# Idle matrix products in three more places of a four-stage kernel: the last two tiles of a scan, the end of a combine, the start of an attention

## Chip, core and metric

The kernel runs on one core of one Trainium2 chip. The metric is the time of one execution on the device in microseconds (us). The engines are named as the profile names them: PE is TensorE (matrix products; PEld are its weight loads), DVE is VectorE, ACT is ScalarE, POOL is GpSimd, SP is SyncE, which issues DMAs.

## What is computed

The input x has 2 sequences of 2048 tokens with 128 features, in float32. Four residual layers follow one another, each on a layer norm of x:

```python
x = x + ssm(layernorm(x))         # state-space block: projection, 4-tap convolution, scan over the tokens, output projection
x = x + soft_moe(layernorm(x))    # 16 experts with 64 slots each; softmax over tokens in, softmax over slots out
x = x + lin_attn(layernorm(x))    # causal linear attention, 16 heads of 8 features
x = x + soft_moe(layernorm(x))    # the same weights once more
```

## The kernel before, in words

One program runs four stages behind one another, and all engines meet at a border between two stages (line 2155). A stage is one function; in it each engine has its own list of work, and semaphores order the lists against each other. Nothing is reordered at run time: on each engine, instructions stand in the order in which the code writes them.

**The scan** (`ssm_scan`) works through 16 tiles of 128 tokens, both sequences at once. The function `periods` writes the list of an engine: a plan is a sequence of pieces, each with an "ahead", and body i of the plan issues each piece for tile i + ahead if that tile exists. For a tile, PE transposes the convolved x (`x_transpose`, L1524), multiplies with the carried state (`from_state`, L1534), forms the products within the tile (`within`, L1546), adds the tile to the state (`increment`, L1554), transposes the gated result (`y_transpose`, L1563) and projects it out (`project_out`, L1572). The last piece belongs to the tile one body earlier. Between these pieces stand other engines: `within` is read by DVE (ssm_y), whose result PE transposes; DVE (ssm_st, then ssm_gd, L1810) and POOL (ssm_gt, L1693) work on that; `project_out` waits for `gt_ready`, and the next `within` waits for `x_added`, which DVE sets after it has added the projected tile to x (L1745). While the scan is in full swing PE also projects later tiles (ZB, CB, XB, lines 72 to 74) between these pieces. For the last two tiles there are no later tiles left, and these projections drop out. The last work of the stage is DVE's statistics of x (L1752).

**The mixture of experts** (`moe`, stage 2 and stage 4) begins with 16 idle products of 256 columns (`keep_busy(16)`, L970), then transposes the tokens (L406) and looks for the maxima of the logits (L948). It ends with `Combine`, whose last products are those of line 711; DVE then scales and adds them to x and takes statistics (L773). An idle product multiplies operands that are at hand and writes into a PSUM bank whose content nobody reads any more.

**The attention** (`linear_attention`, stage 3) has 32 steps of one tile of one sequence each. It too begins with 16 idle products of 256 columns (L1962). While they run, DVE and ACT turn the statistics into scales, and ACT normalises the first tiles. The first pieces of PE are a transposition of x (L1905), the projection to q, k and v (L1911), a transposition of q (L1919), `increment` (L1925) and three triangular sums (`add_up`, L1944). ACT and DVE make the features of q and k from the projection (DVE L2053), POOL multiplies k with v (`products`, L2026), the triangular sums read that product, and DVE reads the sums (L2063). The projection for step 2 stands on PE behind the three sums for step 0.

The idle products before the change are these lines, once in `moe` and once, with another bank, in the attention:

```python
def keep_busy(times):
    for _ in range(times):
        nc.tensor.matmul(AG[1][:, 0:2 * P], c.seh[:, 0:P], c.seh[:, 0:2 * P], start=True, stop=True)
```

Of the kernel before, what the change touches and what calls it, by code (L numbers as in the profile page):

```python
# [10 lines left out]
P = 128  # L11
# [33 lines left out]
def periods(eng, plan, steps, start=2, unroll=2):  # L45

    aheads = [ahead for piece, ahead in plan]

    def body(r, q):
        for piece, ahead in plan:
            if not isinstance(r, int) or 0 <= 2 * r + q + ahead < steps:
                piece(r, q + ahead)

    first = 2 * start // unroll
    end = (steps - unroll - max(aheads)) // unroll + 1
    for i in range(-max(aheads), unroll * first):  # L60
        body(0, i)
    with eng.Fori(first, end) as r:
        for q in range(unroll):
            body(r if unroll == 2 else unroll // 2 * r, q)
    for i in range(unroll * end, steps - min(aheads)):
        body(0, i)
# [766 lines left out]
def moe(nc, c, name, store=False):  # L833
# [5 lines left out]
    with ExitStack() as ctx:  # L839
# [6 lines left out]
        def pb(what):  # L846
            return ctx.enter_context(nc.psum_tensor(f"{name}_{what}", [P, 512], F32))
# [18 lines left out]
        MB = [pb(f"M{i}") for i in range(2)]  # L866
# [56 lines left out]
        def _(pe):  # L923
# [136 lines left out]
            def between(j):  # L1060
                def piece():
                    if -1 <= j <= 1:
                        (total, spread_inverse, fold)[j + 1](NP - 1)
                    if j == 1:
                        pe.wait_ge(slots_low, NP - 1)
                    if j == 2:
                        pe.wait_ge(slots_low, NP)
                return piece
# [4 lines left out]
            for j in range(-1, SB + 1):  # L1073
                if j == SB:
                    combine.on_tensor(pe, -combine.LEAD, 1 - combine.LEAD, experts, first_row, unit_row)
                experts.on_tensor(pe, j, slots_ready, banks_free, between(j))
            combine.on_tensor(pe, 1 - combine.LEAD, combine.STEPS, experts, first_row, unit_row)

        @block.vector
        def _(dve):  # L1080
# [344 lines left out]
def ssm_scan(nc, c, name, xT, dt_half, a, ecum, etot):  # L1425


    with ExitStack() as ctx:
        def sem(what):
            return nc.alloc_semaphore(f"{name}_{what}")  # L1430
# [30 lines left out]
        xs_ready, bc_ready, zt_ready, tap_ready = sem("xs_ready"), sem("bc_ready"), sem("zt_ready"), sem("tap_ready")  # L1461
        th_ready, dd_ready, bt_ready = sem("th_ready"), sem("dd_ready"), sem("bt_ready")
        gm_ready, xt_ready, xw_ready, x_added = sem("gm_ready"), sem("xt_ready"), sem("xw_ready"), sem("x_added")
# [5 lines left out]
        CBf = CB[:, :, :, :].rearrange("p n b t -> p (n b t)")  # L1469
        ew_in, ew_hi, ew_split = [sem("ew_in0"), sem("ew_in1")], sem("ew_hi"), sem("ew_split")  # L1470
        K = TILES
# [9 lines left out]
        def at(r, q):  # L1481
            return 2 * r + q, q % 2

        @block.tensor
        def _(pe):
            def project(bank, col, frees, done):
# [80 lines left out]
            def project_out(r, q):  # L1567
                k, pp = at(r, q)
                pe.wait_ge(gt_ready, k + 1)
                for b in range(BATCH):  # L1570
                    for n in range(2):
                        last = nc.tensor.matmul(YB[:, b * P:(b + 1) * P], gt[:, n, b, :], c.woutT[:, n, :],  # L1572
                                                start=(n == 0), stop=(n == 1))
                last.then_inc(out_done, 1)

            pe.wait_ge(zeroed, 2)
            periods(pe, ((x_transpose, 0), (from_state, 0), (project_out, -1), (decay, 1), (within, 0), (products, 1),
                         (increment, 0), (project(ZB, 0, (zg_ready,), z_proj), 2), (y_transpose, 0),
                         (project(CB, 2 * CH, (bc_ready, gm_ready, bt_ready), bc_proj), 2),
                         (project(XB, CH, (xg_ready,), x_proj), 2)), K)  # L1580
# [255 lines left out]
def linear_attention(nc, c):  # L1836
# [4 lines left out]
    with ExitStack() as ctx:  # L1841
# [56 lines left out]
        @block.tensor  # L1898
        def _(pe):
            def x_transpose(r, q):  # L1900
                i, t, b = at(r, q)
                pe.wait_ge(xn_ready, i + 1)
                wait(pe, xT_ready, i)
                wait(pe, qT_ready, i - 2)
                nc.tensor.transpose(XB[:, 0:P], xn[:, b, :], c.ident[:, :]).then_inc(x_transposed, 1)  # L1905

            def project(r, q):
                i, t, b = at(r, q)
                pe.wait_ge(xT_ready, i + 1)
                wait(pe, qk_ready, i)  # L1910
                nc.tensor.matmul(QB[:, 0:3 * DM], xT[:, b, :], c.wqkvT[:, :], start=True, stop=True)\  # L1911
                    .then_inc(qkv_done, 1)

            def q_transpose(r, q):
                i, t, b = at(r, q)
                pe.wait_ge(qk_ready, i + 1)
                wait(pe, qT_ready, i)
                pe.wait_ge(xT_ready, min(i + 2, STEPS) if isinstance(i, int) else i + 2)
                nc.tensor.transpose(QT, qk[:, b, 0:DM], c.ident[:, :]).then_inc(q_transposed, 1)  # L1919

            def increment(r, q):
                i, t, b = at(r, q)
                pe.wait_ge(v_ready, i + 1)
                wait(pe, inc_masked, i)
                nc.tensor.matmul(IB[:, b * HE:(b + 1) * HE], qk[:, b, DM:2 * DM], vx[:, b, :, :],  # L1925
                                 start=isinstance(i, int) and i == 0, stop=isinstance(i, int) and i >= STEPS - 2,
                                 skip_group_check=True).then_inc(inc_done, 1)

            def from_state(r, q):
                i, t, b = at(r, q)  # L1930
                pe.wait_ge(qT_ready, i + 1)
                wait(pe, inc_masked, i - 1)
                wait(pe, o_ready, i)
                nc.tensor.matmul(NB[:, 0:HE], qT[:, q % 4, :], st[:, b, before_tile(q), :], start=True, stop=True)\
                    .then_inc(inter_done, 1)

            def add_up(n):
                def piece(r, q):
                    i, t, b = at(r, q)
                    if n == 0:  # L1940
                        pe.wait_ge(kv_ready, i + 1)
                    wait(pe, w_ready, PARTS * (i - 1) + n + 1)
                    lo, hi = (h * AE * AD for h in HEADS[n])
                    nc.tensor.matmul(CUM[n][:, 0:hi - lo], c.upto[:, :], kv[:, b, lo:hi], start=True, stop=True)\  # L1944
                        .then_inc(cum_done, 1)
                return piece

            def o_transpose(r, q):
                i, t, b = at(r, q)
                pe.wait_ge(o_ready, i + 1)  # L1950
                wait(pe, x_added, i)
                nc.tensor.transpose(OB[:, 0:P], o[:, b, :], c.ident[:, :]).then_inc(o_transposed, 1)

            def project_out(r, q):
                i, t, b = at(r, q)
                pe.wait_ge(oT_ready, i + 1)
                nc.tensor.matmul(OB[:, P:2 * P], oT[:, b, :], c.waoT[:, :], start=True, stop=True).then_inc(out_done, 1)

            def keep_busy(times):

                for _ in range(times):
                    nc.tensor.matmul(OB[:, 0:2 * P], c.seh[:, 0:P], c.seh[:, 0:2 * P], start=True, stop=True)  # L1962

            keep_busy(16)
            pe.wait_ge(zeroed, 2)
            periods(pe, ((o_transpose, -2), (add_up(0), 1), (project_out, -2), (add_up(1), 1), (x_transpose, 4),
                         (add_up(2), 1), (q_transpose, 2), (project, 3), (increment, 2), (from_state, 0)),
                    STEPS, unroll=4)

        @block.scalar  # L1970
# [216 lines left out]
```

## Time and profile before

| what | value |
|---|---|
| time, median of three runs | 913.96 us |
| the three runs | 913.83, 913.96 and 917.26 us |
| time of the profiled execution | 917.07 us |
| its span, first to last instruction | 915.4 us |
| mean granted clock of PE over the span | 0.964 |
| busy: PE, DVE, ACT, POOL | 829.0, 649.9, 601.1, 445.0 us |

The span runs from the first to the last recorded instruction; the 1.7 us between span and time lie around it. A busy time is a sum over all stages, which have different limits. "PEclk" is the share of PE's full clock that the chip granted in a stretch: 1.00 is the level of 2.4 GHz, 0.50 that of 1.2 GHz.

### The profile page before, as it was taken

The numbers are of one execution on the slowest core, as the hardware profiler recorded it, in microseconds if no ns is written. First come the engines' busy times: TensorE is split into PE (matmuls) and PEld (weight loads), VectorE is DVE, ScalarE is ACT, GpSimd is POOL, SyncE is SP. The second block draws the span as 40 slices with busy tenths as digits, with TensorE's granted clock in tenths as the row PEclk, the third lists the DMA queues.
The fourth block names the chain that finished last, engine by engine and source line by source line (L and its number), as shares of the span: only waits on it lengthen the run. The fifth ranks groups of instructions, "written<-read, shape, count | busy, mean of one in ns | idle before, by whom it ended". The sixth has DMA issues, their size and how long they took to land. (4 is left out here: it accounts for less than half of the span.)

```text
span 915.4 us, 17996 instructions
## 1 busy us (share of the span) xinstructions
PE 829.0 (91%) x5819; PEld 536.5 (59%) x5819; DVE 649.9 (71%) x1573; ACT 601.1 (66%) x1324; POOL 445.0 (49%) x371
## 2 busy tenths in 40 slices
PE   2759999998789999989999799999789999989998
PEld 2538777776534444666667466665334444766665
DVE  5746777776476666478786499999766575578774
ACT  2756766666337667788888454543347667888887
POOL 2127888888583222332222398989573222322222
PEclk9869999999699999999999799999899999999999
DMA  5010111111000000000000000000000000000001
GB/s 152 1 34 18 37 50 37 34 34 35 1 1 1 1 1 1 2 1 2 2 1 1 1 1 0 0 0 0 1 1 1 1 1 1 2 1 25 24 19 30
DMA packets 18557, 12.74 MB, mean 14 GB/s; under 512 B 3204, under 2 KB 17976, under 8 KB 18488
## 3 DMA queue, kind: packets, MB, share of 16 engines
q1 hardware_dynamic: 15784, 9.23, 3.5%
q0 software_dynamic: 544, 2.10, 0.7%
q8 instruction: 39, 0.64, 0.3%
q10 hardware_dynamic: 2160, 0.53, 0.3%
q14 instruction: 30, 0.25, 0.1%
HBM read 9.76 MB, written 2.10 MB: 13 GB/s over the span
## 5 line engine op out<-in xcount | busy, mean ns | idle before, releaser
L820 POOL TENSOR_TENSOR moe_el<-moe_e,moe_eh 128x512 f16<-128x512 f32 x42 | 48.6, 1158 | 158.4 <-ACT moe_e L804 158.4
L1230 POOL TENSOR_TENSOR moe_el<-moe_e,moe_eh 128x512 f16<-128x512 f32 x42 | 48.6, 1156 | 154.4 <-ACT moe_e L1175 154.4
L1084 DVE TENSOR_REDUCE moe_mx<-moe_M 128x1 f32<-128x512 f32 x128 | 82.9, 685 | 35.2 <-PE moe_M L948 35.2
L801 ACT ACTIVATE moe_eh<-moe_L,sc 128x512 f16<-128x512 f32 x128 | 87.9, 687 | 26.8 <-PE moe_L L681 25.7
L1172 ACT ACTIVATE moe_eh<-moe_L 128x512 f16<-128x512 f32 x128 | 76.3, 596 | 33.6 <-PE moe_L L938 33.6
L748 DVE TENSOR_REDUCE moe_comb_mx<-moe_M 128x1 f32<-128x512 f32 x112 | 75.6, 684 | 13.9 <-PE moe_M L656 13.9
L1944 PE MATMUL att_CUM<-att_kv,upto 128*128 128x360 f32 (+1 forms) x192 | 79.4, 509 | 0.9 <-POOL att_kv L2026 0.3
L1102 DVE TENSOR_TENSOR moe_el<-moe_L,moe_eh 128x512 f16<-128x512 f32 x86 | 58.2, 683 | 30.8 <-ACT moe_L L1178 30.8
L2026 POOL TENSOR_TENSOR att_kv<-att_qk,att_vx 128x1152 f32<-128x1152 f32 x32 | 69.6, 2174 | 20.8 <-DVE att_qk L2053 18.3
L736 DVE TENSOR_TENSOR moe_el<-moe_L,moe_eh 128x512 f16<-128x512 f32 x86 | 59.1, 688 | 28.5 <-ACT moe_L L808 28.3
L808 ACT ACTIVATE moe_L<-moe_L,sc 128x512 f32<-128x512 f32 x86 | 56.9, 662 | 2.8
L703 PE MATMUL moe_A<-moe_eo,moe_eh 128*128 128x129 f16 x320 | 53.4, 220 | 0.0
L994 PE MATMUL moe_A<-moe_el,moe_xh 128*128 128x512 f16 x128 | 48.6, 380 | 5.2 <-DVE moe_el L1102 3.7
L705 PE MATMUL moe_A<-moe_eo,moe_eh 128*128 128x128 f16 x320 | 53.3, 218 | 0.0
L1178 ACT ACTIVATE moe_L<-moe_L 128x512 f32<-128x512 f32 x86 | 50.1, 582 | 2.7
L936 PE MATMUL moe_L<-seD,moe_xT 128*128 128x512 f16 x128 | 48.5, 379 | 1.8 <-DVE moe_xT L415 1.8
L1668 POOL TENSOR_TENSOR ssm_pr<-ssm_dd,ssm_gm 128x1024 f32<-128x1024 f32 x16 | 37.9, 2366 | 24.2 <-DVE ssm_gm L1784 24.2
L1759 DVE SCALAR_TENSOR_TENSOR ssm_XB<-ssm_xs,convw,ssm_XB 128x256 f32<-128x256 f32 x96 | 42.1, 485 | 10.0 <-ACT ssm_XB L1595 8.9
L2063 DVE TENSOR_TENSOR att_w<-att_CUM,att_qk 128x360 f32<-128x360 f32 (+1 forms) x96 | 47.4, 548 | 2.2 <-issue 1.1
L991 PE MATMUL moe_A<-moe_eh,moe_xh 128*128 128x512 f16 x128 | 48.6, 379 | 0.0
L679 PE MATMUL moe_L<-moe_xT,seD 128*128 128x512 f16 x128 | 48.5, 379 | 0.0
L681 PE MATMUL moe_L<-moe_xT,seD 128*128 128x512 f16 x128 | 48.5, 379 | 0.0
(349 smaller groups left out, 2570.2 us busy)
## 6 DMA issues: line engine op xcount, KB each, us to landing
x_res<-in_x_dram POOLq DMA_DIRECT2D x2, 1024.0 KB, 11.2
ssm_ew<-in_Wg SPq DMA_DIRECT2D x16, 128.0 KB, 2.1
ssm_ew<-in_Wu SPq DMA_DIRECT2D x16, 128.0 KB, 2.2
ssm_ew<-in_Wd SPq DMA_DIRECT2D x16, 128.0 KB, 2.2
out<-x_res SPq DMA_DIRECT2D x16, 128.0 KB, 1.8
se_nat<-in_slot_embeds ACTq DMA_DIRECT2D x1, 512.0 KB, 4.9
wp_nat<-in_in_proj_w SPq DMA_DIRECT2D x1, 384.0 KB
wout_nat<-in_out_proj_w SPq DMA_DIRECT2D x1, 128.0 KB
```

Source lines behind the costliest of these rows:

```text
L703: nc.tensor.matmul(out, self.eh[:, r, tok], eo[:, b, k, DM:2 * DM + 1], start=(k == 0 and q == 0), stop=False, skip_group_check=True)
L705: nc.tensor.matmul(out[:, 0:P], self.eh[:, r, tok], eo[:, b, k, 0:DM], start=False, stop=False, skip_group_check=True)
L736: self.nc.vector.tensor_tensor(self.el[:, n % self.RING, :], self.LB[n % self.BANKS][:, :], self.eh[:, n % self.RING, :], ALU.subtract).th ...
L748: nc.vector.tensor_reduce(self.mx[:, s, h:h + 1], self.MB[i % 2][:, :], AX.X, ALU.max).then_inc(self.maxed, 1)
L801: nc.scalar.activation(self.eh[:, r, :], bank[:, :], ACT.Exp, bias=c.sc[:, k:k + 1]).then_inc(self.exp_hi, 1)
L808: nc.scalar.activation(bank[:, :], bank[:, :], ACT.Exp, bias=c.sc[:, k:k + 1]).then_inc(self.exp_done, 1)
L1084: last = nc.vector.tensor_reduce(mx[:, j, c4:c4 + 1], MB[i % 2][:, :], AX.X, ALU.max).then_inc(maxed, 1)
L1102: nc.vector.tensor_tensor(el[:, n % RING, :], LB[n % BANKS][:, :], eh[:, n % RING, :], ALU.subtract)\
L1172: nc.scalar.activation(eh[:, n % RING, :], LB[n % BANKS][:, :], ACT.Exp).then_inc(exp_hi, 1)
L1178: nc.scalar.activation(LB[n % BANKS][:, :], LB[n % BANKS][:, :], ACT.Exp).then_inc(exp_done, 1)
L1944: nc.tensor.matmul(CUM[n][:, 0:hi - lo], c.upto[:, :], kv[:, b, lo:hi], start=True, stop=True)\
L2026: nc.gpsimd.tensor_tensor(kv[:, b, :].rearrange("p (h e d) -> p h e d", h=AH, e=AE), k, v, ALU.mult)\
```

## The change

The change adds idle products in four places and edits nothing else. In the scan, a new piece `keep_busy` is issued once each: 5 products of 512 columns behind `from_state` of the last tile, 8 behind its `y_transpose`, 7 behind the last `project_out`. They write the bank CB, and wait until its last readers are done. Behind the last product of the combine stand 9 products of 512 columns, in the first mixture of experts only. The attention starts with 28 idle products of 256 columns in place of 16, and a new piece `warm` adds 6 more in each of three places: behind the first transposition of x, behind the first projection and behind the second.

```diff
@@ moe, tensor
             combine.on_tensor(pe, 1 - combine.LEAD, combine.STEPS, experts, first_row, unit_row)
+            if not store:
+                for _ in range(9):
+                    nc.tensor.matmul(MB[0][:, :], c.seh[:, 0:P], c.seh[:, 0:512], start=True, stop=True)
@@ ssm_scan
+        def once(tile, work):
+
+            def piece(r, q):
+                if isinstance(r, int) and 2 * r + q == tile:
+                    work()
+            return piece
@@ ssm_scan, tensor
+            def keep_busy(times):
+
+                def work():
+                    for free in (bc_ready, gm_ready, bt_ready):
+                        pe.wait_ge(free, K)
+                    for _ in range(times):
+                        nc.tensor.matmul(CBf, c.wph[:, 0:P], c.wph[:, 0:512], start=True, stop=True)
+                return work
+
             pe.wait_ge(zeroed, 2)
-            periods(pe, ((x_transpose, 0), (from_state, 0), (project_out, -1), (decay, 1), (within, 0), (products, 1),
+            periods(pe, ((once(K - 1, keep_busy(8)), -1), (x_transpose, 0), (from_state, 0), (once(K - 1, keep_busy(5)), 0),
+                         (project_out, -1), (once(K - 1, keep_busy(7)), -1), (decay, 1), (within, 0), (products, 1),
@@ linear_attention, tensor
-            keep_busy(16)
+            def warm(r, q):
+                if isinstance(r, int) and 0 <= 2 * r + q < 3:
+                    keep_busy(6)
+
+            keep_busy(28)
             pe.wait_ge(zeroed, 2)
             periods(pe, ((o_transpose, -2), (add_up(0), 1), (project_out, -2), (add_up(1), 1), (x_transpose, 4),
-                         (add_up(2), 1), (q_transpose, 2), (project, 3), (increment, 2), (from_state, 0)),
+                         (add_up(2), 1), (q_transpose, 2), (project, 3), (warm, 4), (increment, 2), (from_state, 0)),
                     STEPS, unroll=4)
```

On PE, the end of the scan stands like this before the change (line, operation, what it writes and reads, its form and how often; ssm_TB, GB and YB are the banks of the pieces named above):

```order
L1524 MATMUL ssm_TB<-ident,ssm_xg 128x128 x4
L1534 MATMUL ssm_GB<-ssm_st,ssm_bc 128x256 x2
L1572 MATMUL ssm_YB<-woutT,ssm_gt 128x128 x4
L1546 MATMUL ssm_YB<-ssm_xt,ssm_pr 128x64 x8
L1554 MATMUL ssm_TB<-ssm_xw,ssm_bt 128x256 x2
L1563 MATMUL ssm_YB<-ident,ssm_y 128x128 x4
L1572 MATMUL ssm_YB<-woutT,ssm_gt 128x128 x4
```

The same place on PE with the change (the lines are numbered 10 higher here, and line 1592 is the new piece):

```order
L1534 MATMUL ssm_TB<-ident,ssm_xg 128x128 x4
L1544 MATMUL ssm_GB<-ssm_st,ssm_bc 128x256 x2
L1592 MATMUL ssm_CB<-wph 128x512 x5
L1582 MATMUL ssm_YB<-woutT,ssm_gt 128x128 x4
L1556 MATMUL ssm_YB<-ssm_xt,ssm_pr 128x64 x8
L1564 MATMUL ssm_TB<-ssm_xw,ssm_bt 128x256 x2
L1573 MATMUL ssm_YB<-ident,ssm_y 128x128 x4
L1592 MATMUL ssm_CB<-wph 128x512 x8
L1582 MATMUL ssm_YB<-woutT,ssm_gt 128x128 x4
L1592 MATMUL ssm_CB<-wph 128x512 x7
```

No product of the scan has moved against another; 5 and 8 idle products stand ahead of the two last output projections, and 7 stand between the last one and the border.

On PE, the border from the combine to the attention, and the attention's first pieces, with the change (line 1080 and line 1982 are idle products; line 1925 is the transposition of x, 1931 the projection, 1939 the transposition of q, 1945 `increment`):

```order
L711 MATMUL moe_L<-moe_eo,moe_el 128x129 x2
L1080 MATMUL moe_M<-seh 128x512 x9
L839 UNCONDITIONAL_BRANCH
L1918 UNCONDITIONAL_BRANCH
L1982 MATMUL att_OB<-seh 128x256 x28
L1925 MATMUL att_XB<-ident,att_xn 128x128
L1982 MATMUL att_OB<-seh 128x256 x6
L1925 MATMUL att_XB<-ident,att_xn 128x128
L1931 MATMUL att_QB<-wqkvT,att_xT 128x384
L1982 MATMUL att_OB<-seh 128x256 x6
L1925 MATMUL att_XB<-ident,att_xn 128x128
L1939 MATMUL att_XB<-ident,att_qk 128x128
```

Before, the 9 are missing, the 28 are 16, and the two transpositions of x follow one another directly; the order of the other pieces is the same.

## Rows read from the trace of the kernel before

**Rows 1.** The profile's page: span, and granted clock in 40 equal slices of it.

```profile
span 915.4 us, 17996 instructions
...
PEclk9869999999699999999999799999899999999999
```

**Rows 2.** Stretches: from:to, length, busy time (count) of each engine, granted clock, DMA.

```profile
225.70:229.10 3.40, 1.56 (x12) 1.40 (x12) 0.42 (x1) 1.49 (x8) 3.40 (x3) 1.00 0.00 0
229.10:246.20 17.10, 12.25 (x52) 9.47 (x51) 7.87 (x29) 5.00 (x10) 6.92 (x9) 0.50 0.00 1
502.20:505.60 3.40, 1.39 (x20) 1.04 (x19) 2.87 (x11) 0.05 (x1) 0.00 (x0) 1.00 0.02 7
505.60:519.20 13.60, 10.42 (x30) 5.70 (x31) 3.82 (x17) 7.82 (x19) 4.11 (x4) 0.50 0.00 0
```

**Rows 3.** Timeline, scan's last tile and border: start, length, instruction, count, [idle before <-releaser].

```profile
226.93 1.16 PE L1572 MATMUL ssm_YB<-woutT,ssm_gt 128*128 128x128 f32 x8 [1.54 <-POOL ssm_gt L1693]
...
228.70 3.28 PE L1546 MATMUL ssm_YB<-ssm_xt,ssm_pr 128*128 128x64 f32 x16 [0.61 <-DVE x_res L1745]
...
231.77 2.02 PE L1554 MATMUL ssm_TB<-ssm_xw,ssm_bt 128*128 128x256 f32 x4
...
234.69 0.87 DVE L1810 SCALAR_TENSOR_TENSOR ssm_gd<-ssm_xg,dcol,ssm_YB 128x256 f32<-128x256 f32 x2
...
236.95 2.08 PE L1572 MATMUL ssm_YB<-woutT,ssm_gt 128*128 128x128 f32 x8 [2.30 <-POOL ssm_gt L1693]
...
239.52 0.49 DVE L1752 BATCH_NORM_STATS2 st<-x_res 128x6 f32<-128x128 f32 x2
...
241.20 3.57 PE L970 MATMUL moe_A<-seh 128*128 128x256 f16 x16 [2.17 <-PEq L2155]
```

**Rows 4.** Timeline, the same pieces of the tile before, PE alone.

```profile
219.35 1.90 PE L1546 MATMUL ssm_YB<-ssm_xt,ssm_pr 128*128 128x64 f32 x16
...
221.80 1.03 PE L1554 MATMUL ssm_TB<-ssm_xw,ssm_bt 128*128 128x256 f32 x4
```

**Rows 5.** Timeline of PE, start of both mixtures of experts.

```profile
247.82 0.38 PE L948 MATMUL moe_M<-moe_xT,seZ 128*128 128x512 f16 x1
...
649.46 3.31 PE L970 MATMUL moe_A<-seh 128*128 128x256 f16 x16 [1.64 <-PEq L2155]
...
656.08 0.38 PE L948 MATMUL moe_M<-moe_xT,seZ 128*128 128x512 f16 x1
```

**Rows 6.** Timeline, border from combine to attention.

```profile
503.38 0.28 PE L711 MATMUL moe_L<-moe_eo,moe_el 128*128 128x129 f16 x2
...
504.81 0.86 DVE L773 BATCH_NORM_STATS2 st<-x_res 128x6 f32<-128x128 f32 x4
...
506.86 3.57 PE L1962 MATMUL att_OB<-seh 128*128 128x256 f16 x16 [3.20 <-PEq L2155]
```

**Rows 7.** Timeline, the attention's first pieces on PE, and POOL's second product.

```profile
510.47 0.45 PE L1905 MATMUL att_XB<-ident,att_xn 128*128 128x128 f32 x1
...
511.60 1.49 PE L1911 MATMUL att_QB<-wqkvT,att_xT 128*128 128x384 f32 x2
...
515.00 1.49 PE L1911 MATMUL att_QB<-wqkvT,att_xT 128*128 128x384 f32 x2
...
516.98 2.70 PE L1944 MATMUL att_CUM<-att_kv,upto 128*128 128x432 f32 x4
...
518.12 2.17 POOL L2026 TENSOR_TENSOR att_kv<-att_qk,att_vx 128x1152 f32<-128x1152 f32 x1 [1.20 <-DVE att_qk L2053]
...
520.34 0.81 PE L1911 MATMUL att_QB<-wqkvT,att_xT 128*128 128x384 f32 x2
...
521.24 1.49 PE L1944 MATMUL att_CUM<-att_kv,upto 128*128 128x432 f32 x4
```

**Rows 8.** Timeline, products of 512 columns in f16 behind one another.

```profile
260.80 0.38 PE L936 MATMUL moe_L<-seD,moe_xT 128*128 128x512 f16 x1 [0.91 <-DVE moe_xT L415]
261.02 0.38 PE L937 MATMUL moe_L<-selD,moe_xT 128*128 128x512 f16 x1
```

## The prediction

> **What bounds the kernel now.** I read the page first for the granted clock. Of forty slices of 22.9 us (915.4 / 40) five show less than 9 tenths [rows 1]; the reader is to see the 6 in the eleventh (229 to 252 us) and the 7 in the twenty-third (503 to 526), which lie at the edits. Stretches show them sharply: PE runs at half its clock from 229.1 to 246.2 us, which is the last tile of the scan, the border and the start of the mixture of experts, and from 505.6 to 519.2, which is the border behind the combine and the first steps of the attention [rows 2]. Before the first fall PE had been busy for 1.56 of 3.40 us, before the second for 1.39 of 3.40 [rows 2]; the rest of both stretches it waited. The half clock is 0.50 in the column, the 1.2 GHz level; full is the 2.4 GHz level.
>
> Next I read the timeline where the clock is low, and asked which pieces of PE end a wait there. In the last tile there is one chain: `within` on PE, DVE, `increment` on PE, DVE's update of the state and gating, POOL's gate, the last output projection on PE, DVE's residual and statistics [rows 3]. PE stands idle for 2.30 us ahead of the output projection [rows 3], so the chain runs through all engines, and a slower PE piece in it is late by its whole excess. The same holds at the start of the attention, where everything follows from a few projections [rows 7]. The rest of the kernel runs at full clock or is not touched by an edit.
>
> **The scan's last tile, if the clock stays up.** The same pieces of the tile before, at full clock, give the durations. `within` takes 1.90 us [rows 4] in place of 3.28 [rows 3]; from 228.70 it ends at 230.60 and not at 231.98. `increment` begins 0.21 us before that end (231.77 against 231.98) and takes 1.03 us [rows 4] in place of 2.02 [rows 3]: it ends at 231.42 and not at 233.79. DVE begins its gating 0.90 us behind that (234.69 - 233.79), so at 232.32, and takes 0.87; from its end to the output projection there are 1.39 us of POOL and hand-over (236.95 - 235.56). The projection starts at 234.58, 2.37 us earlier. It takes 1.16 us, as the one before it did at full clock, in place of 2.08 [rows 3], and ends at 235.74 in place of 239.03: 3.29 us earlier. DVE's last two pieces take 0.98 us (240.01 - 239.03), so DVE ends at 236.72 in place of 240.01.
>
> **What the idle products cost there.** Products of 512 columns follow each other every 0.22 us at full clock [rows 8]. Five take 1.1 us and stand where PE is idle for 1.54 us [rows 3]: hidden, with 0.4 us to spare. Eight take 1.76 us and begin at about 232.3, when the transposition that DVE's gating waits for is done; they end at 234.1, ahead of the 234.58 at which the projection's input comes: hidden by 0.5 us. Seven take 1.54 us behind the last projection, to 237.28, and DVE ends at 236.72. Next on PE is the border, where everybody waits for everybody; in the trace the next stage's first product came 1.19 us behind DVE's last piece (241.20 - 240.01) [rows 3] and at the next border again 1.19 us (506.86 - 505.67) [rows 6], and no row shows PE as the last at a border of this kind. So the cost lies between 0 (PE passes the border without waiting for its own results) and 0.56 us. I take 0.56, the dear end, since both borders seen followed the latest engine at the same distance. Sum for the scan: -3.29 + 0.56 = -2.7 us.
>
> **The start of the mixture of experts** begins earlier and gains nothing more. Its first idle product and its first product for the maxima lie 6.62 us apart (247.82 - 241.20) [rows 3, 5]; in stage 4 they lie 6.62 us apart too (656.08 - 649.46) [rows 5], though its sixteen idle products took 3.31 us and not 3.57 [rows 3, 5], as the clock rose earlier in them. ACT and DVE set this stretch. A bound on the other side stands under the rivals.
>
> **The border to the attention.** PE's last real product ends at 503.66, DVE's last piece at 505.67 [rows 6]. Nine idle products of 0.22 us end at 505.64: hidden by 0.03 us, so 0, and at most a tenth of a microsecond. PE is then idle for 1.2 us at the border and not for 3.20 [rows 6]. I take it that the clock stays up. Sixteen idle products took 3.57 us at half clock, 0.22 each [rows 6]; 28 at full clock take half of that each, 3.1 us, from 506.86 to 509.96, and the first transposition starts at 510.47 [rows 7]: hidden by 0.5 us.
>
> **The attention's first pieces, if the clock stays up.** The first projection ends at 513.09 now (511.60 + 1.49) [rows 7]. With the change, six idle products (0.66 us) follow the first transposition; they end at about 511.3, and the second transposition, which went ahead of the projection at 511.36, starts there. The projection starts at about 511.4 and takes 0.81 us, as at full clock [rows 7]: it ends at 512.2, 0.9 us earlier. The next six run while ACT and DVE make the features, in a stretch of 1.91 us until the second projection (515.00 - 513.09) [rows 7], and the last six fall into the wait for POOL's product: both hidden. POOL's first product and the first triangular sum follow from the first projection, so they too are 0.9 us earlier. The sums of step 0 take 2.70 us in their first four records at half clock and 1.49 us at full [rows 7]: 1.2 us less, and the third projection stands behind them on PE. It starts 0.9 + 1.2 = 2.1 us earlier than 520.34 [rows 7]. From there on, both are at full clock, and the shift stays. POOL's second product, at 518.12 [rows 7], depends on the second projection, which is itself 0.68 us shorter (1.49 - 0.81): 0.9 + 0.68 = 1.6 us earlier. So the gain is 1.6 us if POOL sets what follows and 2.1 if PE does. I take 2.1, as the features for POOL's third product come out of the third projection.
>
> **Sum.** -2.7 - 2.1 = -4.8 us against the profiled execution's own 917.07: 912.3. That execution lies 3.1 us above the median of the three runs shown, 913.96, and two of those three lie at 913.8 to 914.0. They are not in the trace, and they may have lost less to the clock than the profiled one. The median therefore moves by less than the sum, -1.7 us, which is 0.2%. About 0.5% (4.6 us) is what a measurement of this kernel can tell from no change.
>
> The Trainium skill, "TensorE: Matmul & The Clock Gate", part 1, says that the point at which the clock switches varies between executions of one kernel. No row of this one trace can show that; the three times are 3.4 us apart. By it the shorter executions may have had the clock up where this one lost it. The row alone gives 912.3 us for an execution like the profiled one; a median over executions that had nothing to lose would be that of the second rival, 914.7 us.
>
> **Rivals.** First, the shorter executions carry these losses as well, and differ elsewhere, say in the first tiles of the scan, where the second and third slices show a low clock too [rows 1]. Then 913.96 - 4.8 = 909.2 us. For it speaks that the low clock at the start lies ahead of every edit; against it, that a loss of 3.29 us in the scan is nearly the difference between the two groups of times.
>
> Second, the shorter executions never lost the clock at the two places, and keep only the costs: 0.56 us for the seven products, and up to 0.2 us for the six that stand ahead of the second transposition. Also, the sixteen idle products at the start of the mixture of experts last half as long at full clock, and PE is idle behind them; if the clock falls there, the search for the maxima begins at half clock, at an extra cost of 0.44 us for each search product with the two idle products behind it (0.22 + 2 x 0.11 us at full clock [rows 6, 8], twice that at half), and of about 1 us if two or three searches are hit and nothing covers them. From 913.96 that gives 914.2 to 915.7, say 914.7.
>
> Third, the other side: the clock falls in the scan all the same, before the eight products start. Nothing in the trace rules it out: between 225.70 and 229.10 only five products are added, 1.1 us of work to the 1.56 there [rows 2]. Then the idle products take twice as long and stand ahead of real ones. Eight take 3.5 us in a gap of 2.30 [rows 3]: +1.2 us. Seven take 3.1 us beside DVE's 0.98: +2.1. In place of -2.7 the scan gives +3.3: 917.07 + 3.3 - 2.1 = 918.3, 4.3 us over the median. If the clock is low at the attention as well, 28 products at 0.22 us end at 513.0, 2.6 us behind 510.47 [rows 7], and the time is 917.07 + 3.3 + 2.6 = 923.0. The point from which it decides is whether the clock is up when the eight start, since the five hold no other piece up.
>
> **How the numbers follow.** Chances: forecast 0.56, first rival 0.13, second 0.22, third 0.09. The forecast's own range is 911.2 (border cost 0, a little less lost at the start than in the profile) to 913.6 (1.6 for 2.1 in the attention and the start of the experts 0.8 dearer). The range to hold 8 in 10 runs from 909.2, the first rival, to 915.6, the second; it leaves out the third and the lower half of the first. Faster by over 0.5% means below 909.4: most of the first rival, 0.12. Slower by over 0.5% means above 918.5: half of the third, 0.05. The rest, 0.83, lies within 0.5%.
>
> **What would show it.** Right: a granted clock of 1.00 from 226 to 240 and from 502 to 520; `within` of the last tile near 1.90 us, the last projection near 1.16, the seven ending half a microsecond behind DVE; the first two projections of the attention at 0.81 us and the third 10.8 to 11.5 us behind the stage's first idle product, where it is 13.48 now (520.34 - 506.86) [rows 6, 7]. Wrong: a clock of 0.50 in those stretches with idle products at 0.43 us each; or all of it as forecast and a time unchanged, which would mean that the shorter executions had nothing to lose.

## The result and the profile after

| | before | after |
|---|---|---|
| median | 913.77 us (14 runs, 913.05 to 917.26) | 911.93 us (14 runs, 911.02 to 913.2) |
| profiled execution, its span | 917.07 us, 915.4 | 912.68 us, 911.0 |
| mean granted clock of that span | 0.964 | 0.981 |

The ratio of the times is 0.9975, 95% interval 0.9966 to 0.9984: a gain of a quarter of a per cent, 1.8 us between the medians and 2.3 by the ratio, inside the 0.5% that was called no change. The two profiled executions are 4.39 us apart.

The page of the changed kernel, span and granted clock in 40 slices:

```profile
span 911.0 us, 18117 instructions
...
PEclk9869999999999999999999999999899999999999
```

The 6 of the eleventh slice and the 7 of the twenty-third are gone [rows 1]; what is left lies ahead of the edits (second and third slices) and at the attention's end. Over the two places the stretches (columns as in [rows 2]) show full clock throughout:

```profile
226.00:240.00 14.00, 10.98 (x70) 7.38 (x69) 4.88 (x17) 2.77 (x9) 8.14 (x9) 1.00 0.01 1
502.00:520.00 18.00, 15.11 (x87) 10.02 (x86) 8.42 (x29) 10.13 (x28) 6.77 (x5) 1.00 0.00 0
```

The timeline of the scan's last tile after the change (lines 10 or 20 higher than in [rows 3]; line 1592 is the idle products):

```profile
225.69 1.24 PE L1592 MATMUL ssm_CB<-wph 128*128 128x512 f16 x5
...
227.39 1.16 PE L1582 MATMUL ssm_YB<-woutT,ssm_gt 128*128 128x128 f32 x8 [0.46 <-POOL ssm_gt L1713]
...
229.16 1.97 PE L1556 MATMUL ssm_YB<-ssm_xt,ssm_pr 128*128 128x64 f32 x16 [0.61 <-DVE x_res L1765]
...
230.96 1.08 PE L1564 MATMUL ssm_TB<-ssm_xw,ssm_bt 128*128 128x256 f32 x4
...
232.40 1.89 PE L1592 MATMUL ssm_CB<-wph 128*128 128x512 f16 x8
...
235.02 1.16 PE L1582 MATMUL ssm_YB<-woutT,ssm_gt 128*128 128x128 f32 x8 [0.72 <-POOL ssm_gt L1713]
236.01 1.67 PE L1592 MATMUL ssm_CB<-wph 128*128 128x512 f16 x7
...
236.67 0.49 DVE L1772 BATCH_NORM_STATS2 st<-x_res 128x6 f32<-128x128 f32 x2
...
238.91 1.91 PE L970 MATMUL moe_A<-seh 128*128 128x256 f16 x16 [1.23 <-PEq L2179]
```

`within` takes 1.97 us where [rows 3] had 3.28, the last output projection 1.16 where it had 2.08. The five and the eight leave PE waiting 0.46 and 0.72 us for POOL: they are hidden. The seven are not. DVE ends at 237.16, the seven at 237.68, and the next stage begins 1.23 us behind the seven, 1.75 behind DVE; without them it was 1.19 behind DVE.

The attention's start on PE after the change (line 1080 and 1982 are idle products; see [rows 6, 7]):

```profile
501.18 2.10 PE L1080 MATMUL moe_M<-seh 128*128 128x512 f16 x9
...
502.49 0.86 DVE L773 BATCH_NORM_STATS2 st<-x_res 128x6 f32<-128x128 f32 x4
...
504.54 3.22 PE L1982 MATMUL att_OB<-seh 128*128 128x256 f16 x28 [1.25 <-PEq L2179]
...
508.14 0.30 PE L1925 MATMUL att_XB<-ident,att_xn 128*128 128x128 f32 x1 [0.39 <-ACT att_xn L2001]
508.28 0.82 PE L1982 MATMUL att_OB<-seh 128*128 128x256 f16 x6
...
509.04 0.81 PE L1931 MATMUL att_QB<-wqkvT,att_xT 128*128 128x384 f32 x2
...
513.75 1.60 PE L1964 MATMUL att_CUM<-att_kv,upto 128*128 128x432 f32 x4 [0.36 <-POOL att_kv L2050]
...
516.01 0.81 PE L1931 MATMUL att_QB<-wqkvT,att_xT 128*128 128x384 f32 x2
```

The nine end at 503.28, DVE at 503.35. The first projection ends 5.31 us behind the stage's first idle product (6.23 in [rows 6, 7]), the third starts 11.47 us behind it (13.48).

From here on I measure each profiled execution between four marks on PE, each the start of a row: the scan's last transposition of x, the first idle product of the experts, of the attention, and of the last stage. Before, these are 223.90, 241.20, 506.86 and 649.46; after, 224.36, 238.91, 504.54 and 645.10.

| profiled execution | time | scan's end | experts | attention |
|---|---|---|---|---|
| before | 917.07 | 17.30 | 265.66 | 142.60 |
| before, second profile | 916.61 | 17.12 | 265.62 | 142.75 |
| before, scan delayed | 916.13 | 14.90 | 265.58 | 141.96 |
| after | 912.68 | 14.55 | 265.63 | 140.56 |
| after, second profile | 912.53 | 14.56 | 265.60 | 140.55 |
| scan's products alone | 916.75 | 14.55 | 265.60 | 144.26 |
| attention's and combine's alone | 912.07 | 14.83 | 265.58 | 140.51 |
| without the seven | 910.32 | 13.99 | 265.66 | 140.53 |
| the 28 alone | 913.31 | 14.90 | 265.61 | 142.72 |
| without the three times six | 913.30 | 14.55 | 266.79 | 141.94 |
| 16 in place of the 8 | 914.14 | 15.29 | 266.77 | 141.29 |
| scan's start filled | 909.00 | 13.99 | 265.59 | 140.54 |
| and attention's end filled | 910.93 | 14.00 | 266.75 | 140.13 |
| scan's start and border filled | 912.26 | 13.99 | 265.61 | 141.32 |

### The profile page after: what moved, and what is told of

Its sections match the earlier page's. It is cut to its first block and busy times, and to the rows that moved or that the text cites. A ratio compares the mean times of both kernels' runs of the same rounds, so it can differ in the third digit from the quotient of the medians.

```text
span 911.0 us, 18117 instructions
## 1 busy us (share of the span) xinstructions
PE 827.5 (91%) x5878; PEld 535.4 (59%) x5878; DVE 649.9 (71%) x1573; ACT 600.9 (66%) x1324; POOL 444.5 (49%) x371
```

## The experiments

Theory A, that of the prediction: the change gains by holding the clock at two places, and the median moves less than the profiled execution because other executions of the kernel before lose less there. Theory B: they lose the same there and differ ahead of the edits. Code cuts below show the lines that matter and leave out the rest.

**The kernel before, once more, and with the scan delayed.** The first is unchanged. The second adds work on unused memory ahead of the scan:

```diff
+        pad = sb("pad", [P, 8, 512])
...
+            for k in range(6):
+                nc.vector.memset(pad[:, k, :], 0.0)
             dve.wait_ge(dt_done, NG)
```

> The kernel before once more, for a second profile of it. Theory A (the shorter executions lost less clock at the two edited places): an execution near 913.5 us shows the last `within` of the scan near 1.9 us, or the attention's first two projections at 0.81 us, and its low stretches at these places are shorter together by about 3 us of lost time than in the first profile. Theory B (they differ only ahead of the edits, in the first tiles of the scan): `within` near 3.28 us and both projections at 1.49 us as in the first profile, from stage border to stage border the same times, and the first half of the scan 3 us shorter.

> The kernel before with six memsets of unused memory on DVE ahead of its work between the inputs and the scan, so that everything from the scan on comes some 1.5 to 3 us later against the start; the computation is the same. Theory A (where the clock falls at the two places changes with when the kernel gets there): the profile shows other low stretches than 229 to 246 and 505 to 519, the time from the last tile's transposition to the experts' first idle product differs from 17.3 us by over 1 us (down to 14), or that of the attention from 142.6, and the whole may be no longer than before in spite of the delay. Theory B: 17.3 and 142.6 us again, and the delay stands whole in the time.

The second profile repeats the first: 916.61 us, 17.12 and 142.75. It did not catch a shorter execution, so by itself it tells nothing of them. The delayed kernel does: its scan starts at 60.07 us, 2.65 us later than in the first profile, and yet it took 916.13 us, 0.9 less. Its stretches, and the pieces of the last tile:

```profile
222.00:236.80 14.80, 9.79 (x69) 7.96 (x68) 8.63 (x20) 4.42 (x13) 8.95 (x8) 1.00 0.08 22
236.80:243.70 6.90, 4.73 (x21) 3.67 (x22) 3.04 (x15) 2.68 (x3) 1.86 (x4) 0.51 0.00 0
506.50:509.90 3.40, 3.28 (x16) 2.26 (x16) 2.31 (x12) 3.20 (x5) 0.86 (x2) 0.50 0.02 5
513.30:516.70 3.40, 3.13 (x7) 1.79 (x8) 0.46 (x2) 1.79 (x7) 2.17 (x1) 0.50 0.00 0
```

```profile
230.93 1.97 PE L1549 MATMUL ssm_YB<-ssm_xt,ssm_pr 128*128 128x64 f32 x16 [0.61 <-DVE x_res L1748]
...
236.79 2.08 PE L1575 MATMUL ssm_YB<-woutT,ssm_gt 128*128 128x128 f32 x8 [2.45 <-POOL ssm_gt L1696]
```

With the same instructions from the scan on, the clock falls one piece later: `within` still runs at full clock (1.97 us), only the last projection does not (2.08), and the scan's end takes 14.90 us in place of 17.30. In the attention it falls twice for a short while, 141.96 us in place of 142.60. So the loss at these places is not the same in every execution: theory A, as far as that. That the delay brought this about is not shown. Two kernels below whose scan is also that of before, without a delay, fell as late (scan's end 14.83 and 14.90 us), and the first of them reached its last tile at 223.59 us, between the two profiles of before (223.90 and 223.30). The Trainium skill, "TensorE: Matmul & The Clock Gate", part 1, says that the point of the switch varies between executions of one kernel; these runs agree: the clock fell 5.2 us behind the scan's last transposition of x in the first profile (229.1 - 223.90) and 10.7 behind it in this one (236.8 - 226.14).

**Each half of the change alone.** One kernel keeps the scan's three pieces and takes the rest back; the other keeps the combine's nine, the 28 and the `warm` pieces, and takes the scan's back.

```diff
# the scan alone: back to before in the other two places
-                for _ in range(9):
-                    nc.tensor.matmul(MB[0][:, :], c.seh[:, 0:P], c.seh[:, 0:512], start=True, stop=True)
-            keep_busy(28)
+            keep_busy(16)
-                         (add_up(2), 1), (q_transpose, 2), (project, 3), (warm, 4), (increment, 2), (from_state, 0)),
+                         (add_up(2), 1), (q_transpose, 2), (project, 3), (increment, 2), (from_state, 0)),
# combine and attention alone: back to before in the scan
-            periods(pe, ((once(K - 1, keep_busy(8)), -1), (x_transpose, 0), (from_state, 0), (once(K - 1, keep_busy(5)), 0),
-                         (project_out, -1), (once(K - 1, keep_busy(7)), -1), (decay, 1), (within, 0), (products, 1),
+            periods(pe, ((x_transpose, 0), (from_state, 0), (project_out, -1), (decay, 1), (within, 0), (products, 1),
```

> The idle products of the scan alone (5, 8, 7); combine and attention as before. Theory A: the border of the scan comes 2.7 us earlier than in the first profile of before, but against the median of before little: 0 to -1.3 us. Theory B: -2.7 us against the median. A third theory, that the clock would have stayed up in the scan in most executions anyway: +0.6 us, the price of the seven.

> The idle products behind the combine and in the attention alone; the scan as before. Theory A: about -1 us against the median of before (somewhere between 0 and -2.1), with the upper times near 917 still there but lowered by 2. Theory B: -2.1 us. The stretch from the attention's first idle product to that of the last stage takes 140.6 us in either theory, as in the profile after.

The scan alone: 912.97 us against 914.02 on the same chip, 1.0 us between the medians, ratio 0.9982 (0.9972 to 0.9992, so 0.7 to 2.6 us). Combine and attention alone: 911.52, 2.5 us between the medians, ratio 0.9968 (0.9957 to 0.9979, so 1.9 to 3.9 us). For the scan this is what theory A said (0 to -1.3); theory B's -2.7 lies just outside the interval. For the attention it is more than theory A's -1 and near theory B's -2.1, and the upper times near 915 that theory A expected are missing: the longest of nine is 912.63. So theory A fits the scan and theory B the attention, and the median's gain is mostly the attention's. Why the scan brings little shows in the profile of the second kernel, whose scan is that of before:

```profile
228.38 1.97 PE L1556 MATMUL ssm_YB<-ssm_xt,ssm_pr 128*128 128x64 f32 x16 [0.61 <-DVE x_res L1764]
...
234.24 2.00 PE L1582 MATMUL ssm_YB<-woutT,ssm_gt 128*128 128x128 f32 x8 [2.45 <-POOL ssm_gt L1712]
```

There the clock fell at 234.35, behind the chain's long pieces, and the scan's end took 14.83 us without a single idle product; with all of them it is 14.55. In an execution like this the scan's part is worth 0.3 us, in one like the first profile 2.7. The scan alone also shows that the attention's loss changes between executions: it took 144.26 us there, 1.7 more than in the first profile of before, with a low clock from 505.6 to 519.3 as there, and a longer one at its end. Over all profiles with an unchanged part this gives the two medians: of five with the scan of before, two lost 2.6 to 2.8 us against 14.55 and three about 0.3 (17.30, 17.12, 14.90, 14.83 and, with the 28 alone, 14.90); of four with the attention of before, all lost, 1.4 to 3.7 us against 140.56 (142.60, 142.75, 141.96, 144.26).

**Without the seven.**

```diff
-                         (project_out, -1), (once(K - 1, keep_busy(7)), -1), (decay, 1), (within, 0), (products, 1),
+                         (project_out, -1), (decay, 1), (within, 0), (products, 1),
```

> The changed kernel without the seven products behind the last output projection. If the border waits for PE's results: the next stage's first product comes 1.2 us behind DVE's last piece and not 1.75, and the time is 0.5 us below the changed kernel, 911.4 us. If what the seven do is hold the clock over the border: low clock in the start of the experts, at a cost of 0 to 1 us, and the time is the same as the changed kernel's or up to 0.5 us above it.

```profile
233.22 1.16 PE L1582 MATMUL ssm_YB<-woutT,ssm_gt 128*128 128x128 f32 x8 [0.72 <-POOL ssm_gt L1713]
...
234.87 0.49 DVE L1772 BATCH_NORM_STATS2 st<-x_res 128x6 f32<-128x128 f32 x2
...
236.55 0.80 PE L970 MATMUL moe_A<-seh 128*128 128x256 f16 x3 [2.17 <-PEq L2179]
```

The next stage follows 1.19 us behind DVE's end (236.55 - 235.36), and the scan's end takes 13.99 us, 0.56 less than after: the border waits for PE's results, and the seven cost just what they stand over. The clock fell at 236.2, and the experts took 265.66 us all the same. The median is 911.25 us, ratio 0.9972 (0.9960 to 0.9984); beside the changed kernel's 0.9975 and, repeated on another chip, 0.9973, that is no difference a median can show. The 0.56 us are shown by the profiles.

**The changed kernel again.** No edit.

> The changed kernel once more, on the chip of the runs beside it. Both theories: 1.8 us below the median of before, as measured; against the kernel without the seven products +0.5 us.

911.90 us against 914.75, ratio 0.9973 (0.9959 to 0.9986): the result repeats.

**The 28 alone, and all but the six.** The first keeps of the whole change only `keep_busy(28)`; the second takes only the `warm` pieces out.

```diff
# the 28 alone, against before
-            keep_busy(16)
+            keep_busy(28)
# without the six, against the change
-                         (add_up(2), 1), (q_transpose, 2), (project, 3), (warm, 4), (increment, 2), (from_state, 0)),
+                         (add_up(2), 1), (q_transpose, 2), (project, 3), (increment, 2), (from_state, 0)),
```

> Of the whole change only the 28 idle products at the attention's start in place of 16; nothing behind the combine, nothing between the first pieces, nothing in the scan. If the 28 alone bring the clock up before the first projection: the attention takes 140.3 us (the 0.2 us of the six ahead of the second transposition saved) and the median falls by 2.5 us, as with the whole attention part. If the nine behind the combine are needed: the 28 start at a low clock in the profile, 0.21 us each, the first transposition is up to 2.6 us late, and the median falls by less than 1 us or rises.

> The changed kernel without the three times six products between the attention's first pieces; the nine behind the combine and the 28 stay. If the nine and the 28 suffice: the clock stays up, the second transposition starts 0.2 us sooner, the attention takes 140.3 us against 140.56, and the time is 0.2 us below the changed kernel (same within the interval). If the six are what holds the clock while the first features are made (as in the run with the 28 alone, where it fell again 9.5 us into the stage): a low stretch at the first triangular sums, 141.5 to 142.8 us for the attention, and the time 1 to 2 us above the changed kernel.

The 28 alone give nothing: 914.87 us, ratio 1.0002 (0.9987 to 1.0017). On PE:

```profile
503.03 4.52 PE L1978 MATMUL att_OB<-seh 128*128 128x256 f16 x28 [3.19 <-PEq L2171]
507.39 0.27 PE L1921 MATMUL att_XB<-ident,att_xn 128*128 128x128 f32 x1
...
508.24 0.81 PE L1927 MATMUL att_QB<-wqkvT,att_xT 128*128 128x384 f32 x2
...
512.95 3.01 PE L1960 MATMUL att_CUM<-att_kv,upto 128*128 128x432 f32 x4 [1.02 <-POOL att_kv L2042]
```

The clock fell in the border (502.32), where PE waited 3.19 us; the 28 ran at half clock in part, 4.52 us in place of 3.22, and brought it up in time for the projection (0.81). But they held up the first transposition, which came 4.36 us into the stage (507.39 - 503.03) where after had 3.60 (508.14 - 504.54). Then it fell again at 512.56, within the 1.02 us that PE waited for the first key-value products, and the first triangular sums took 3.01 us in place of 1.60. The attention took 142.72 us, as much as before.

Without the six, nine and 28 hold the clock over the border, and it falls at the same second point. Timeline and stretches of that kernel:

```profile
510.70 0.33 PE L1939 MATMUL att_XB<-ident,att_qk 128*128 128x128 f32 x1 [1.53 <-DVE att_qk L2073]
...
512.95 3.01 PE L1964 MATMUL att_CUM<-att_kv,upto 128*128 128x432 f32 x4 [1.02 <-POOL att_kv L2046]
```

```profile
242.80:246.20 3.40, 3.31 (x14) 1.97 (x13) 1.36 (x2) 2.15 (x5) 3.31 (x5) 0.50 0.00 0
512.40:515.90 3.50, 2.95 (x5) 1.55 (x6) 1.25 (x3) 0.69 (x3) 2.66 (x2) 0.51 0.00 0
```

141.94 us for the attention against 140.56, so the six are worth 1.4 us in this profile, though each of them stands in a wait. The time is 913.13 us, ratio 0.9988 (0.9974 to 1.0003). The upper of the two stretches is another matter: the clock fell in the experts' transpositions, and that stage took 266.79 us in place of 265.6.

**Sixteen in place of the eight.**

```diff
-            periods(pe, ((once(K - 1, keep_busy(8)), -1), (x_transpose, 0), (from_state, 0), (once(K - 1, keep_busy(5)), 0),
+            periods(pe, ((once(K - 1, keep_busy(16)), -1), (x_transpose, 0), (from_state, 0), (once(K - 1, keep_busy(5)), 0),
```

> The changed kernel with 16 products in place of 8 ahead of the scan's last output projection. If idle products stand in the way of real ones once the gap is used up: eight more take 1.7 us, the gap left is 0.7 us by the profile after, so the last output projection starts 1.0 us later, the scan's border too, and the time is 1 us above the changed kernel, 912.9 us. If PE could pass them: no change.

```profile
231.27 3.62 PE L1592 MATMUL ssm_CB<-wph 128*128 128x512 f16 x16
...
234.72 1.05 PE L1582 MATMUL ssm_YB<-woutT,ssm_gt 128*128 128x128 f32 x8
```

The projection no longer waits for POOL but for the idle products, and the scan's end takes 15.29 us: +0.74, where 1.0 was expected. The median rose by more, to 914.08, ratio 0.9989 (0.9976 to 1.0002); the profile has a low clock in the experts' transpositions again (266.77) and an earlier one at the attention's end (141.29), which the sixteen do not touch. How often these come in other executions is not known.

**Versions that go further.** The scan's first two tiles run in part at half clock before [rows 1], as in this stretch of the second:

```profile
68.70:72.10 3.40, 3.40 (x16) 2.82 (x15) 0.52 (x1) 1.53 (x5) 1.55 (x1) 0.50 0.00 0
```

This version leaves out the seven and fills PE's waits ahead of and in these tiles:

```diff
+            for _ in range(11):                      # ahead of the sums that end the inputs, into VB
+                nc.tensor.matmul(VB[:, :], c.seh[:, 0:P], c.seh[:, 0:512], start=True, stop=True)
             pe.wait_ge(a_ready, 1)
+            fill(4)()                                # the same into YB, ahead of the scan's first wait
             pe.wait_ge(zeroed, 2)
+                         (once(0, fill(8)), 1), (increment, 0), (project(ZB, 0, (zg_ready,), z_proj), 2), (once(0, fill(3)), 1), (y_transpose, 0),
```

> The changed kernel without the seven products, and with idle products ahead of and in the first two tiles of the scan (11, 4, 8 and 3 of 512 columns), where the profile shows a low clock until 61 us and from 68 to 71. If the clock alone holds these tiles up: the projections of the first tile take half as long (2 us less) and 1 to 1.5 us come from the second low stretch, 3 us together, 908.5 us. If their inputs hold them up: no gain, and up to 1 us lost to idle products ahead of real ones.

```profile
53.70:58.00 4.30, 2.65 (x15) 1.38 (x14) 1.43 (x6) 1.79 (x4) 1.13 (x3) 1.00 0.03 7
58.00:76.00 18.00, 17.00 (x108) 12.01 (x107) 10.75 (x22) 12.25 (x29) 10.36 (x7) 1.00 0.14 43
```

910.07 us against 914.75, ratio 0.9949 (0.9931 to 0.9967). From the first projection of the scan to its last transposition there are 163.56 us (221.28 - 57.72) where before had 166.48 (223.90 - 57.42): 2.9 of the 3 us expected. That compares single profiles: in all eleven without this filling the stretch takes 165.43 to 166.53 us, and in the three with it 163.56, 163.59 and 164.41, so it is worth 1.0 to 3.0. The next version adds 6 and 2 products into CUM[0] in the waits of the attention's last two steps:

```diff
+                    pe.wait_ge(w_ready, PARTS * STEPS)
+                for _ in range(times):                # 6 behind the output projection of step 29, 2 behind that of step 30
+                    nc.tensor.matmul(CUM[0][:, :], c.seh[:, 0:P], c.seh[:, 0:512], start=True, stop=True)
```

> The version without the seven and with the filled start of the scan, and 6 and 2 products of 512 columns in PE's waits at the attention's last steps, where all profiles show the clock falling. If the last transposition and output projection are held up by the clock: 0.27 and 0.49 us in place of 0.47 and 0.80, the attention 0.5 us shorter, 140.0 us, and the time 909.6 us, 0.55% below before. If they are not: 910.1 us as without these products.

The attention takes 140.13 us, 0.4 less, as expected, and the median does not follow: 910.84, ratio 0.9951 (0.9931 to 0.9970). In its profile the experts take 266.75 us, and the clock falls again at 643.16, after the border: the last stage takes 266.79 us (909.22 - 642.43) where before had 265.9. In this profile less was won ahead of the border (0.4 us) than was lost behind it (0.9). Whether the added products bring that fall about is not shown.

The last version goes back to the first of these three, puts 4 products behind the last output projection, and 24 in place of 16 at the start of the first experts:

```diff
+                         (project_out, -1), (once(K - 1, keep_busy(4)), -1), (decay, 1), (within, 0), (products, 1),
-            keep_busy(16)
+            keep_busy(16 if store else 24)
```

> The version with the filled start of the scan, with 4 products in place of none (7 in the change) behind the last output projection, and 24 in place of 16 idle products at the start of the first mixture of experts. If the clock falls at the experts' transpositions in a part of the executions, as two profiles show, at 1.15 us each: that stage takes 265.6 us again, the four end before DVE and cost nothing (the scan's last part 14.0 us), and the time is 0.3 to 0.6 us below the version without them, 0.9945 of before. If the border itself lets the clock fall: 24 products at 0.21 us, the first transposition up to 1 us late, and the time is the same or up to 1 us higher.

909.72 us against 914.63, ratio 0.9946 (0.9930 to 0.9962): not distinguishable from 0.9949. The four cost nothing (13.99 us). The experts took 265.61, but without the 24 they had taken 265.59 in the first of the three, so what the 24 are worth is not shown. Both versions beat the kernel before by half a per cent and, by the middle of their intervals, the changed one by a quarter.

## Why the prediction came out right, point by point

- **Median.** Forecast 912.3, measured 911.93; forecast -1.7 us, measured -1.84. The reason given for the median moving less than the profiled execution was that other executions had lost less. For the scan the profiles show it (three of five lost 0.3 us); for the attention they do not (all four lost 1.4 us or more), and its part alone won 2.5 us in the median where 2.1 were forecast for the profiled execution. So that the median comes within 0.4 us of the forecast is in part luck: the forecast took the 3.1 us between the profiled execution and the median as not there to be won, and the two halves alone won 3.5 us between them. For the executions that were only timed, the granted clock over the whole span is on record: 0.961 to 0.973 in 79 of before, the longer ones mostly lower (correlation -0.77), and 0.975 to 0.981 in 26 of the changed kernel. By the middle values, 0.968 and 0.979, an execution of before spent an estimated 58 us at half clock ((1 - 0.968) x 2 x 913, as each microsecond at 0.50 takes half a microsecond off the mean) and one of the changed kernel 38; the profiled one of before, at 0.964, spent 66. So a middle execution of before had some 20 us of low clock more than a changed one, and the profiled one 28; where in the kernel, a mean over the span does not tell.
- **Scan.** Forecast 2.7 us from the profiled execution, measured 17.30 - 14.55 = 2.75. `within` 1.97 for the 1.90 taken, the last projection 1.16 as taken, the eight hidden by 0.72 us for the 0.5 forecast, the seven 0.56 us as taken from the dear end of the range: the run without them shows the same 0.56.
- **Border to the attention.** The nine end 0.07 us ahead of DVE: nothing, as forecast. The 28 end at 507.76, ahead of 508.14: hidden, as forecast, but only because the nine kept the clock up; in the profile of the 28 alone the first transposition came 0.76 us later.
- **Attention.** The first projection ends 0.92 us earlier (forecast 0.9), the third starts 2.01 us earlier (2.1), the whole stage is 2.04 us shorter.
- **The six.** The three sixes were costed as hidden, the first only just (the second rival gave it up to 0.2 us). That held: the first projection starts 4.50 us into the stage with them (509.04 - 504.54) and 4.49 without. What the working did not see is what they are for: it took the clock as held once the 28 had passed. The run without them shows it falling 8.7 us into the stage (512.44 - 503.76), at a cost of 1.4 us.
- **Start of the experts.** Forecast: no gain, and a rival cost of about 1 us if the clock falls there. In the profile after it did not (265.63 against 265.66). In three other profiles (without the six, with the sixteen, and with the attention's end filled) it fell in the transpositions of the first or of the second mixture of experts, which made that stage 266.75 to 266.79 us long, 0.9 to 1.2 us more than after. So the second rival's mechanism and its price are real in a part of the executions, though the searches are only one part of it: the last twelve transpositions of the first experts took 2.34 to 2.82 us where after they took 1.88. The rival's premise, that the shorter executions had nothing to lose, is not borne out: the median is 911.93 and not 914.7, and all four profiles with the attention of before lost time in it.
- **First rival** (the shorter executions carry the same losses and differ elsewhere, 909.2): out by the median, and out for the scan; for the attention the profiles and the part alone are nearer to it than to the forecast's reason. Its remark that the first tiles of the scan hold time of their own was right, as the filled start shows.
- **Third rival** (the clock falls all the same): in none of the profiles with the scan's five and eight did it fall before the last projection. That the five are needed for it was not tried by themselves.
- **What stays open** is how the timed executions of before divide among these losses, and why the medians of the two halves (1.0 and 2.5 us) do not add up to that of the whole (1.8 and 2.9 us in the two sets of runs of the changed kernel).

## What to carry to other kernels

Where a profile shows PE at half clock, price the pieces that end a wait there at their full-clock durations from a neighbouring tile, and fill the waits that come before the fall. Here products that fit a wait cost nothing that a profile shows, and those behind a stage's last real product cost the time by which they outlast the other engines (0.52 us past DVE, 0.56 us of cost). When one low stretch is lifted the clock can fall again at a later wait, so look at the whole chain of waits behind it, as with the six here. And when single executions differ by more than the gain, compare stage by stage: the profiled execution is one case, and other profiles, also of kernels that leave the stage as it was, show others.

## What the runs showed that was not expected

- In the attention without the six, the clock fell within the second of two waits of 1.53 and 1.02 us, between which PE had worked at full clock; since the border PE had not waited longer than that. In the eight profiles with the three times six products it did not fall there.
- The profiled execution with a delay of 2.65 us ahead of the scan was 0.9 us shorter than the one without. The delay need not be the cause: profiles of the same scan without one differ as much.
- The border between stages waits for PE's last idle product: 1.23 us from its end to the next stage, 1.19 from DVE's where DVE is last.
